# Global attention on one core: value products of two key tiles issued together, every second turn

## What was changed

The value products are issued in even turns alone, behind that turn's second column product: those of the two turns before it, one behind the other. Turn 0 takes the last two of the iteration before, and the last two of all follow the loop. Nothing else differs: the work, the buffers and the programs of the other engines are the same.

```diff
@@ -496,9 +496,12 @@
                 mm.then_inc(v_mm, 1)
 
             def v_step(t, k, p, m):
-                if m > 0:
+
+                if m >= 2:
+                    times_v(t, k, p, m - 2)
                     times_v(t, k, p, m - 1)
                 elif not (isinstance(t, int) and t == 0):
+                    times_v(t - 1, k + p - 1, 1 - p, TURNS - 2)
                     times_v(t - 1, k + p - 1, 1 - p, TURNS - 1)
 
             def body(t, k, p):
@@ -509,7 +512,8 @@
                     if ahead:
                         row_scores(*ahead)
                     col_scores(t, k, p, m, 1)
-                    v_step(t, k, p, m)
+                    if m % 2 == 0:
+                        v_step(t, k, p, m)
                     col_scores(t, k, p, m, 2)
                     ahead = unit(t, k, p, 2 * m + 1)
                     if ahead:
@@ -524,7 +528,8 @@
             for u in range(HALF):
                 row_scores(1, 0, 1, u)
             pipelined(pe, NI, [(body, 1)], peel=2)
-            times_v(NI - 1, 0, (NI - 1) % 2, TURNS - 1)
+            for m in (TURNS - 2, TURNS - 1):
+                times_v(NI - 1, 0, (NI - 1) % 2, m)
```

## The computation

```python
def _L0_attn_ref(x, qkv_w, qkv_b, proj_w, proj_b):
    B, S, D, H = (2, 512, 256, 16)
    HD = D // H
    b, s, d = x.shape                       # 8, 1024, 256
    qkv = jnp.einsum('bsd,ed->bse', x, qkv_w) + qkv_b
    qkv = qkv.reshape(b, s, 3, H, HD)
    q = jnp.transpose(qkv[:, :, 0], (0, 2, 1, 3))
    k = jnp.transpose(qkv[:, :, 1], (0, 2, 1, 3))
    v = jnp.transpose(qkv[:, :, 2], (0, 2, 1, 3))
    scale = 1.0 / jnp.sqrt(jnp.asarray(HD, dtype=x.dtype))
    scores = jnp.einsum('bhqe,bhke->bhqk', q, k) * scale
    attn = jax.nn.softmax(scores, axis=-1)
    out = jnp.einsum('bhqk,bhke->bhqe', attn, v)
    ...
x = L0_attn_x
x = _layernorm(x + _L0_attn_ref(x, ...), axis=-1)
...
```

## Baseline

| | us |
|---|---|
| time before, median of 3 (lowest, highest) | 6013.17 (6002.44, 6015.26) |
| the profiled execution's own time | 6021.3 |
| its span | 6019.5 |
| PE / DVE / ACT / POOL busy in the span | 5577.8 / 3994.1 / 3170.0 / 1938.5 |
| row maxima (DVE, 1024 of 1217 ns) | 1218.8 |
| exponentials (ACT, 2048) | 1117.6 |
| column / row / value matmuls (PE) | 707.1 / 633.1 / 546.4 |

### Its profile

How to read it: one execution, slowest core, us unless ns; L and a number is a source line. 1 busy time by engine, 2 the same in 40 slices (tenths; PEclk the granted TensorE clock), 3 DMA queues, 4 the chain that set the end, 5 groups by cost and what they waited for, 6 DMA issues and landing times. The chain is left out here.

```text
span 6019.5 us, 121901 instructions
## 1 busy us (share of the span) xinstructions
PE 5577.8 (93%) x34096; PEld 3159.2 (52%) x34096; DVE 3994.1 (66%) x9514; ACT 3170.0 (53%) x7351; POOL 1938.5 (32%) x2159
## 2 busy tenths in 40 slices
PE   8899999999987999999999899999999989888677
PEld 5222222222224666666555466666655557666466
DVE  7788888888845666666333466666545445588787
ACT  2277777777762666666111366666511122366566
POOL 2000000000004666666111266666512100166454
PEclk9799999999998999999999999999999999999888
DMA  6655666555536010001211100010221137755322
GB/s 214 138 76 75 78 81 81 78 77 75 74 50 205 26 31 28 30 30 32 81 52 45 41 28 31 29 31 28 63 67 56 59 122 229 237 163 166 109 92 81
DMA packets 510992, 495.20 MB, mean 82 GB/s; under 512 B 110784, under 2 KB 415264, under 8 KB 510880
## 3 DMA queue, kind: packets, MB, share of 16 engines
q1 hardware_dynamic: 510880, 493.87, 34.9%
HBM read 323.98 MB, written 168.39 MB: 82 GB/s over the span
## 5 line engine op out<-in xcount | busy, mean ns | idle before, releaser
L581 DVE TENSOR_REDUCE co_neg_max<-co_row_ps 128x1 f32<-128x1024 f32 x1024 | 1218.8, 1217 | 248.4 <-PE co_row_ps L466 246.4
L541 ACT ACTIVATE co_probs<-co_col_ps 128x512 f32<-128x512 f32 x2048 | 1117.6, 597 | 422.3 <-PE co_col_ps L483 395.9
L483 PE MATMUL co_col_ps<-co_q,co_k 99*128 99x512 bf16 x2048 | 707.1, 383 | 9.4 <-ACT co_probs L541 6.6
L1223 POOL TENSOR_TENSOR wa_probs<-wa_probs,wa_recip 128x512 f32<-128x512 f32 x512 | 522.1, 1041 | 459.5 <-DVE wa_recip L1269 459.5
L466 PE MATMUL co_row_ps<-co_k,co_q 96*128 96x512 bf16 x2048 | 633.1, 391 | 13.2 <-DVE co_idb L575 6.3
L1257 DVE CUSTOM_DVE_ANT_0 wa_sim<-wa_s_ps,wa_mask 128x256 f32<-128x256 f32 x1024 | 375.6, 414 | 397.0 <-PE wa_s_ps L1088 363.2
L1149 ACT ACTIVATE wa_probs<-wa_sim,wa_low 128x256 f32<-128x256 f32 x1024 | 510.3, 500 | 194.9 <-DVE wa_low L1257 194.9
L494 PE MATMUL co_o_ps<-co_probs,co_v 128*32 128x512 f32 x4096 | 546.4, 605 | 58.1 <-DVE co_o_sb L606 54.7
L483 PEld LDWEIGHTS co_col_ps<-co_q,co_k 99*128 99x128 bf16 x2048 | 195.4, 96 | 657.5 <-ACT co_probs L541 430.5
L565 POOL COPY co_v<-co_dense 128x512 f32<-128x512 f32 x32 | 19.8, 620 | 1488.0 <-DMA co_dense<-values 1488.0
L1659 DVE SCALAR_TENSOR_TENSOR gf_hg<-gf_a_ps,gf_bias,gf_ge 128x512 f32<-128x512 f32 x160 | 119.7, 748 | 568.3 <-PE gf_a_ps L1512 568.3
(11 more groups left out here) (239 smaller groups left out, 10100.5 us busy)
## 6 DMA issues: line engine op xcount, KB each, us to landing
co_q<-qk_parts SPq DMA_DIRECT2D x384, 128.0 KB, 9.2
co_k<-qk_parts SPq DMA_DIRECT2D x384, 128.0 KB, 12.2
ts_rc<-rec SPq DMA_DIRECT2D x63, 641.0 KB, 4.2
qk_parts<-pj_split SPq DMA_DIRECT2D x48, 512.0 KB, 4.2
rec<-tp_recs SPq DMA_DIRECT2D x16, 1028.0 KB, 5.5
wa_xr<-x SPq DMA_DIRECT2D x128, 128.0 KB, 2.0
x<-wa_out SPq DMA_DIRECT2D x128, 128.0 KB, 1.9
gf_x<-x SPq DMA_DIRECT2D x64, 256.0 KB, 3.3
```

The costliest lines, as they stand in the source:

```text
L483: pe.matmul(col_ps[pos % 3][:], k2[p][0:K2, h, kt * P:(kt + 1) * P], q2[p][0:K2, h, qc * CH:(qc + 1) * CH], start=True, stop=True).then_in ...
L541: act.activation(probs[m % 4][:, h], col_ps[place(m, h) % 3][:], ACT.Exp, scale=float(EA) ** -0.5).then_inc(col_read, 1)
L581: ve.tensor_reduce(neg_max[p][:, u:u + 1], row_ps[u % 2][:].rearrange("r a n -> r (a n)"), AXX, ALU.max, negate=True).then_inc(maxed, 1)
L1223: pool.tensor_tensor(part, part, recip[:, 2 * g:2 * g + 2].rearrange("r (h e) -> r h e", e=1).to_broadcast([P, 2, 2 * WIN]), ALU.mult).the ...
```

## Timing with the edit

The edit cost 0.54% of the run time.

| | us |
|---|---|
| before, median of 5 (lowest, highest) | 6013.17 (6002.44, 6017.67) |
| after, median of 5 (lowest, highest) | 6040.48 (6036.27, 6049.25) |
| after / before | 1.0054, 95% interval 1.0042 to 1.0065 |
| profiled execution after, its own time (span) | 6036.27 (6034.5) |

The changed kernel is slower: by 0.54% as the ratio gives it, about 32 us, and by 27 us between the two medians. The forecast was slower, 6077 us with a range of 6025 to 6125. From 350 to 1650 us of both traces TensorE's granted clock was 1.00, so the clock explains nothing there.

What follows compares the result with a forecast made beforehand. TensorE's fixed sequence bounds the attention stage. The changed pair, 1.93 + 0.86 + 2.36 + 0.09 + 0.69 = 5.93 us, is 0.25 us longer, 64 us over 256 pairs; with copies even, 6077 us, range 6025 to 6125.

Steps and rivals of the forecast that it cites:

- The direction and the chain: Attention stage, plain pair: slower, as VectorE's two maxima delay the next row product; 5.93 us a pair, 0.25 us more; slower 0.83.
- start of VectorE: After two tiles' value products together: VectorE starts its maxima 0.86 us behind column 2.
- hand-over: Between VectorE's second maximum and the row product reusing its buffer: passing from a reader to TensorE takes about 0.09 us.
- the rest: End of the pair, after the buffer is free: two row matmuls and column 1 on TensorE, 0.69 us.
- The saving of the double block: TensorE, value products: one switch in and out saved per pair, 0.0 to 0.15 us; two together take 1.85 to 2.00 us.
- The copies of the sums by VectorE, two an iteration: Two 0.91 us waits per iteration go, but the copy of about 0.7 us stands between the maxima; taken as even.
- The small steps of VectorE: Between the two maxima that set the pair: with the copy they offset the copy waits that go; no separate size.
- The other side: Attention stage: VectorE and ScalarE bridge the block; pair 5.53 us, saving 38 us, copy waits up to 58; 5917 us; faster 0.10.

## Review

### Why the prediction held, and where its sum was off

**The main cause.** The changed kernel is slower, 6040.48 against 6013.17 us, because the double block, the value products of two key tiles issued together, leaves VectorE without row scores. VectorE then has to finish two row maxima before the row product ahead of the next double block may reuse its PSUM buffer. A plain pair of turns, one like most, without a copy of the sums, takes 5.88 us in place of 5.67 us. Three runs show it: with row maxima over half of the scores the changed kernel's pair fell to 5.53 us and its time to 5926.9 us, while the old order with the same short maxima took 5966.58 us; with full maxima and exponentials over half of their columns the pair stayed at 5.88 us.

**The direction and the chain** (said beforehand: two row buffers don't bridge two microseconds, and the pair is double block, start of VectorE, two maxima, hand-over, two row matmuls and a column product, 5.93 us): right, each step within 0.07 us. In the timeline of the changed kernel the double blocks start at 815.05 and 820.93, the column product behind the first at 816.91, the maxima at 817.77, and the row product ahead of the second has its weights loaded at 820.18. Forecast and measured: double block 1.93 and 1.86 us; start of VectorE 0.86 and 0.86 us; two maxima and hand-over 2.45 and 820.18 - 817.77 = 2.41 us; the rest 0.69 and 0.75 us. The sum is 5.93 and 5.88 us; that it came so close is in part luck, as the block was forecast 0.07 us too long and the rest 0.06 us too short. It makes the loss of eight pairs 8 x (5.88 - 5.67) = 1.7 us an iteration, 54 us in all, where 64 us was forecast.

**The saving of the double block** (said: 0.0 to 0.15 us, taken at its middle): it is at the upper end. Two tiles back to back hold TensorE for 1.86 us, the second adding only 0.86 us to the 1.00 us of the first. In both kernels the value products start 0.31 us behind the start of the last column product, about 0.09 us more than the 0.22 us between other products, and the column product behind them has its weights loaded only as they end (at 816.90 for a start at 816.91). The Trainium skill says in "TensorEngine Tiling (Array Packing)", Key Properties, that a change of the tiling mode drains TensorE. By that rule two blocks together save one change into the mode of 32 columns and one back, and the trace agrees as far as its 0.14 us and its 0.09 us gap go; that it is the drain was not tried.

**The copies of the sums by VectorE, two an iteration** (said: the two waits of the value products for the copy go, but the copy now stands between the two maxima that set the pair, and with VectorE's small steps that comes out even): this is the step that missed. The copy does stand there, and where it does the row product waits 0.77 us for VectorE, as this stretch of the changed kernel's timeline shows:

```profile
830.68 0.68 DVE L611 COPY co_o_sb<-co_o_ps 128x512 f32<-128x512 f32 x1
...
831.36 1.22 DVE L586 TENSOR_REDUCE co_neg_max<-co_row_ps 128x1 f32<-128x1024 f32 x1
...
832.63 0.61 PE L466 MATMUL co_row_ps<-co_k,co_q 96*128 96x512 bf16 x2 [0.77 <-DVE co_neg_max L586]
```

But its price was over-counted. Before, a copy turn cost 3.81 - 2.84 = 0.97 us more than a plain one, as the value products waited for the copy while VectorE had a maximum to finish ahead of it:

```profile
846.76 1.22 DVE L581 TENSOR_REDUCE co_neg_max<-co_row_ps 128x1 f32<-128x1024 f32 x1 [0.74 <-PE co_row_ps L466]
...
847.90 0.68 DVE L606 COPY co_o_sb<-co_o_ps 128x512 f32<-128x512 f32 x1
...
848.71 0.64 PE L494 MATMUL co_o_ps<-co_probs,co_v 128*32 128x512 f32 x4 [0.90 <-DVE co_o_sb L606]
```

After, a copy pair costs 6.56 - 5.88 = 0.68 us and 6.49 - 5.88 = 0.61 us more. So the two copies give back 1.94 - 1.29 = 0.65 us an iteration. The small steps of VectorE, forecast as filling that gap, added nothing on balance: of the pairs without a copy two are longer than the rest, by 0.15 and 0.22 us, as two turns were before, by 0.20 and 0.28 us. (The forecast missed these two: it took an iteration as 47.3 us, 1.9 us above sixteen plain turns, from one iteration alone, where the mean of 28 is 47.70 us, 2.3 us above.) The turn that is 0.20 us longer holds a short matmul of TensorE's own, a transpose of what VectorE made from the maxima, and so does the pair that is 0.15 us longer:

```profile
832.10 0.22 PE L474 MATMUL co_col_ps<-co_idb,co_shift 128*96 128x128 bf16 x1
```

What makes the other turn and pair longer was not tried. By the means of 47.70 us an iteration before and 48.61 us after, the loss is 0.9 us and not the 1.7 us of eight longer pairs, so 0.8 us is given back, 25 us in all. This, more than the 10 us of the pair, is why the time is 6040 and not 6077 us: 54 - 25 = 29 us, against a measured 27 us between the medians and 32 us by the ratio. A run in which only the tiles behind the copies were issued together, and all others singly, was a little faster than the kernel before, 0.9988 (0.9978 to 0.9998), with 47.54 us an iteration: the copies' part of the change gains by itself, if only by 0.16 us an iteration.

**The other side** (said: VectorE and ScalarE bridge the block, a pair of 5.53 us): with full maxima they didn't bridge it. Once the maxima were short the pair took 5.53 us, but that the figures agree is luck: 16 matmuls of 0.23 us count the 0.09 us gap ahead of the value products twice, though it now comes once a pair. TensorE alone would need about 2 x 1.84 - 0.09 + 1.86 = 5.45 us (1.84 us is what passed before from the column product behind one set of value products to the next set). What makes up the rest is open; in that run the weight loads of column products waited for exponentials, 0.15 us in one plain pair's row.

**What stays open.** The changed kernel with short exponentials was 16 us under the changed kernel, in one execution. They don't lie in the attention stage: 4273 us of the span followed the stage's last copy on GpSimd, against 4290 us in the changed kernel and 4298 us in the kernel before, though the programs behind it are the same. What makes that part vary is not known. Whether a third PSUM buffer for the row scores would bridge the double block was not tried.

### What to carry to other kernels

Issuing two blocks together on the engine that sets the pace saved something here (0.14 us a pair), but it doubles the time in which the engine's consumers get nothing. A consumer's idle time alone is no loss: with short maxima VectorE sat idle for 2.13 us around a double block, and no row product waited for it. What counts is the chain from one double block to the next: the block (1.86 us), the start of the consumer (0.86 us), its work until the last buffer needed ahead of the next block is free (2.41 us), and the products that still follow (0.75 us). Compare its sum, here 5.88 us, with what the engine needs by itself for the same stretch, here about 5.45 us. Where the chain is longer, the block comes back as a wait. With full maxima, issuing two tiles together gained only where TensorE waited anyway, behind the copies of the sums.

### What the runs showed of the hardware

The float32 value products of four heads in four column groups, 128x32 by 128x512 each, hold TensorE for 1.00 us between products of the full width, and for 0.86 us when the same kind of block stands right ahead. Row maxima of 1024 elements from PSUM, 1.22 us by themselves, follow each other every 1.13 us (4.62 us for four); over 512 elements one takes 0.69 us, 57% of the time for 1024. The exponential of 128x512 took 0.60 us, that of 128x256 0.38 us.
